# Values of a pair between the scores and the transposes on TensorE, in a gated cross-attention layer

## The edit

In each turn the call of `values(p, j)` moves from behind the transposes, projections and small products to just behind the scores. In the very first turn it stays where it was. The orders of the other engines are as before.

```diff
@@ -1460,6 +1460,8 @@
                     p = 8 * b + j
                     if not (last and j >= PAIRS - AHEAD):
                         scores(p + AHEAD, (j + AHEAD) % PAIRS, b + (j + AHEAD) // PAIRS)
+                    if not (first and j == 0):
+                        values(p, j)
                     for h in range(2):
                         if not (last and j == PAIRS - 1):
                             transpose_probs(p + 1, h, (2 * j + 2 + h) % SLOTS)
@@ -1492,7 +1494,8 @@
                             rest_product()
                         if j == REST_AT + 1:
                             rest_everywhere()
-                    values(p, j)
+                    if first and j == 0:
+                        values(p, j)
                     if last and j > 0:
                         last_projection(j - 1)
                     if j == 0 and not last:
```

## The computation

```python
q = layernorm(x) @ Wq + bq ; k = ctx @ Wk + bk ; v = ctx @ Wv + bv     # 16 heads of 64
scores = where(causal or mask, -1e30, q k^T / 8)
attn = softmax(scores)
x = x + tanh(g_xattn) * ((attn @ v) @ Wo + bo)
e = argmax(layernorm(x) @ Wr + br)            # expert of a token
x = x + tanh(g_ffn) * sum_i(relu(x_i @ W1[i] + b1[i]) @ W2[i] + b2[i]) # x_i: layernorm(x), zero where e != i
```

## The kernel as it stood

| | us |
|---|---|
| median of 3 runs | 379.8 (379.69 to 380.9) |
| the profiled execution, its own time | 377.89 |
| the profiled execution, its span in the trace | 376.1 |

### Its profile

The page is one execution under the profiler, slowest core; times in us unless marked ns, Lnnn a source line. Parts: engine busy times, 40 slices in busy tenths (PEclk is TensorE's granted clock), DMA queues, the critical chain, the costliest instruction groups (busy, mean ns, idle before and its releaser), DMA issues.

```text
span 376.1 us, 11208 instructions
## 1 busy us (share of the span) xinstructions
PE 356.8 (95%) x2829; PEld 287.4 (76%) x2829; DVE 280.2 (74%) x1303; ACT 246.1 (65%) x905; POOL 191.6 (51%) x367
## 2 busy tenths in 40 slices
PE   5999998999999999999999999999999988969993
PEld 3777777778877787788778778877786766969993
DVE  4789992989588959886987789588957585766772
ACT  3686783876587767775876587578754446645662
POOL 7255552466446635663367346635653532135754
PEclk9999999999999999999999999999999998998998
DMA  6699220002000200020002000300006704022420
GB/s 212 184 330 296 91 89 0 3 3 89 29 0 0 87 28 0 0 87 28 0 0 101 14 0 0 129 0 0 0 28 270 294 3 127 10 84 79 123 78 12
DMA packets 21402, 27.34 MB, mean 73 GB/s; under 512 B 3625, under 2 KB 16757, under 8 KB 21376
## 3 DMA queue, kind: packets, MB, share of 16 engines
q1 hardware_dynamic: 19776, 23.85, 19.6%
q0 software_dynamic: 1504, 3.16, 2.5%
q10 hardware_dynamic: 96, 0.03, 0.0%
HBM read 18.48 MB, written 9.01 MB: 73 GB/s over the span
## 4 chain that ended last, share of the span: by engine, by line
PE 81%; DVE 8%; DMA 3%; issue 3%; ACT 2%; DVEq 0%; POOLq 0%; ACTq 0%; POOL 0%; SPq 0%
PE ps_kv L1232 16%; PE ps_o L1232 15%; PE ps_s L1232 13%; PE ps_t L1335 11%; PE ps_w L1232 10%; PE ps_q L1232 8%; PE ps_t L1232 5%; DVE masked L790 2%; DVE prob_T L809 1%; DMA out<-tile_out,tile_in 1%; DMA tile_in<-sorted_rows 1%; ACT prob L559 1%; DVE stats L750 1%; PE ps_w L1367 1%; DMA sorted_rows<-rows,slot_i 1%
## 5 line engine op out<-in xcount | busy, mean ns | idle before, releaser
L432 POOL TENSOR_SCALAR prob<-prob,row_inv 128x128 f32<-128x128 f32 (+1 forms) x256 | 104.7, 429 | 135.6 <-DVE row_inv L803 135.5
L559 ACT ACTIVATE prob<-masked,neg_max 128x128 f32<-128x128 f32 (+1 forms) x256 | 113.4, 444 | 65.4 <-DVE neg_max L790 65.2
L790 DVE CUSTOM_DVE_ANT_0 masked<-ps_s,mask_now 128x128 f32<-128x128 f32 (+1 forms) x256 | 78.6, 353 | 23.6 <-PE ps_s L1232 19.4
L809 DVE COPY prob_T<-ps_t 128x384 f32<-128x384 f32 x128 | 67.4, 548 | 2.2 <-PE ps_t L1335 2.1
L1232 PE MATMUL ps_s<-k_T,q_T 64*128 64x128 f32 (+1 forms) x512 | 59.6, 351 | 0.0
L1335 PEld LDWEIGHTS ps_t<-ident,prob 128*128 128x128 f32 x384 | 41.6, 142 | 21.1 <-issue 16.5
L1335 PE MATMUL ps_t<-ident,prob 128*128 128x128 f32 x384 | 56.8, 284 | 0.3 <-DVE prob_T L809 0.3
L1232 PE MATMUL ps_o<-prob_T,v_nat 128*64 128x256 f32 (+1 forms) x512 | 56.4, 341 | 0.0
L559 ACT ACTIVATION_READ_ACCUMULATOR prob<-masked,neg_max 128x1 f32 x256 | 47.8, 187 | 0.0
L1232 PEld LDWEIGHTS ps_o<-prob_T,v_nat 128*64 128x64 f32 x512 | 31.4, 137 | 17.6 <-issue 3.1
L1232 PEld LDWEIGHTS ps_s<-k_T,q_T 64*128 64x128 f32 x512 | 33.8, 188 | 10.1 <-issue 8.7
(11 more groups left out here) (198 smaller groups left out, 562.5 us busy)
## 6 DMA issues: line engine op xcount, KB each, us to landing
ctx_buf<-in_ctx SPq DMA_DIRECT2D x8, 768.0 KB
sorted_rows<-pad_rows SPq DMA_DIRECT2D x8, 642.5 KB, 4.5
tile_in<-sorted_rows SPq DMA_DIRECT2D x24, 128.5 KB, 2.1
packs<-in_L_ffn_W SPq DMA_DIRECT2D x1, 2048.0 KB
packs<-in_L_ffn_W SPq DMA_DIRECT2D x8, 256.0 KB
nat<-in_ctx SPq DMA_DIRECT2D x8, 128.0 KB, 2.8
nat<-in_x SPq DMA_DIRECT2D x1, 768.0 KB, 8.9
w_in<-in_L_xattn_Wk SPq DMA_DIRECT2D x2, 256.0 KB, 4.2
```

Source lines behind the costliest of these rows:

```text
L432: g.tensor_scalar(prob[:, slot, lo:hi], prob[:, slot, lo:hi], row_inv[:, slot, t:t + 1], 1.0, ALU.mult, ALU.mult).then_inc(prob_ready, 1)
L559: s.activation(prob[:, slot, lo:hi], masked[:, slot % 2, lo:hi], ACT.Exp, bias=neg_max[:, slot, t:t + 1], scale=-1.0, accum_out=row_sum[:, ...
L790: v.tensor_tensor_reduce(out=masked[:, slot % 2, lo:hi], in0=ps_s[slot % 2][:, lo:hi], in1=mask_now[:, lo:hi], scale=-SCALE, scalar=FLOOR, ...
L809: v.tensor_copy(prob_T[:, slot % TSLOTS, :], ps_t[slot % 2][:, 0:W3]).then_inc(probT_kept, 1)
```

## Forecast, written ahead of the run

TensorE alone was taken to set the pace, with new waits for ScalarE's o_T copy: 2.2 us times seven batches, 15.4 us, plus about 2 us in the last batch; 379.8 + 17.4 = 397 us, between 387 and 407 us.

## Timing with the edit

The edit cost 4.7% of the run time.

With the values moved up the kernel takes 397.72 us (median of 10 runs, 397.16 to 398.87); the kernel before, run beside it on the same chip, takes 379.74 us. The ratio is 1.047, 95% interval 1.0451 to 1.0489: 18.0 us slower. The profiled execution has a span of 395.3 us.

What follows compares the result with a forecast made beforehand.

Steps and rivals of the forecast that it cites:

- Main cause: Before each pair's values: TensorE, busy 40.00 of 40 us, gains nothing and waits for ScalarE's o_T copy; slower, chance 0.92.
- The self-renewing wait: Pairs with nothing between k/v products and next scores: o_T ready at 173.83 against 173.48, so 0.35 us, recurring.
- the handover: Between the o_T copy's end and the values' start: adds to the 0.35 us wait; no size given.
- The size of a batch: Waits for o_T in pairs 1 to 7: 2.2 us a batch, times seven batches 15.4 us.
- with the same matmuls in another order, only TensorE's waits can change: All of TensorE's reordered products: only what TensorE waits for can change; no separate size given.
- The last batch: No projections there; values come soon behind the prob_T copies where the scores have run out: about 2 us lost.
- 15.4 + 2: Whole kernel: 15.4 us of waits in seven batches plus about 2 us in the last, 17.4 us slower.

## Afterwards

### Why the prediction was right, and which terms were off

The prediction was 397 us between 387 and 407, slower with 0.92; measured were 397.7 us.

**Main cause.** The prediction said that TensorE, busy without a gap, had nothing to gain from earlier values and would wait for ScalarE's o_T copy, which frees the bank of the values. The waits came: 23.6 us of waits for ScalarE's o_T copy in 43 places, none of which the kernel before has. With the o_T copy alone moved ahead of the q, k and v copies on ScalarE, and TensorE left in the changed order, the kernel took 378.3 us against 379.6 us for the kernel before beside it. The transposes and projections come as late behind the scores in that kernel as in the changed one. So the loss is the mismatch of two orders, not the new place of the values. The Trainium skill, page "TensorE: Matmul & The Clock Gate", section "Architectural detail: the array is 16× 32×32, not 1× 128×128", says that ScalarE and VectorE are strict FIFO; the trace agrees: an o_T copy whose values had ended at 194.79 us waited behind copies that could not start before 196.94.

**That lateness of other work could be the cause.** The transposes and projections come 0.87 us later in each turn. They did so too with the o_T copy moved ahead, at 378.3 us. With the values put behind the transposes instead, the projections were as late and 14 of the 18 us came back (383.9 us). So it is not.

**The self-renewing wait.** The prediction said that where no small products stand between the k/v products and the scores, the o_T copy ends 1.09 us and more behind the products and the wait repeats: 0.35 us plus the handover. In turns 3, 4, 5 and 7 the trace has a wait of this kind, most clearly before turn 3: ScalarE idle for 0.91 us until the products end, and the values 0.15 us behind the copy's end. In the turns with the longest waits it is otherwise. Before turns 2 and 6 the k/v products had ended, and ScalarE came without a pause from exponentials that ended late through the q, k and v copies; before turn 1 there are no k and v copies, and the o_T copy follows directly on the exponentials. These three turns hold 2.13 of the 3.52 us of waits in a loop batch. So this step holds in part: the copy's place behind other work of ScalarE is what counts, and the end of the products sets it only in some turns.

**The size of a batch: a right net sum of two wrong terms.** The prediction had waits of 2.2 us a batch (0.35, 0.75, 0.3, 0.2, 0.1, 0.4, 0.1 us for turns 1 to 7) and took seven batches alike. Counted as the time that the values start later than 0.86 us behind the scores, they are 0.55, 0.84, 0.54, 0.29, 0.16, 0.74 and 0.40, together 3.52 us. The handover of 0.15 us, left out of each, explains about 1 us of the difference. But a loop batch grew only from 36.32 to 38.85 us, by 2.53, as the starts of two output projections in a row show (kernel before, then changed kernel):

```profile
167.55 3.84 PE L1232 MATMUL ps_w<-wo_s,o_T 128*128 128x128 f32 x32
...
203.86 3.84 PE L1232 MATMUL ps_w<-wo_s,o_T 128*128 128x128 f32 x32
```

```profile
179.79 3.74 PE L1232 MATMUL ps_w<-wo_s,o_T 128*128 128x128 f32 x32
...
218.65 3.74 PE L1232 MATMUL ps_w<-wo_s,o_T 128*128 128x128 f32 x32
```

The step that missed is the claim that, with the same matmuls in another order, only TensorE's waits can change: without its waits the changed order is about 1.0 us a batch shorter. The kernel with the o_T copy moved ahead says the same: its batch takes 36.11 us with 0.79 us of late values in it, so 35.3 us without them. By turns, 0.15, 0.15 and 0.18 us come from turns 0, 3 and 4, where small products had stood between values and scores, and 0.2 us from around the output projection, which had stood there too; 0.2 and 0.14 us come from turns 1 and 7, where the q product had come late behind the transposes. These last two were short waits that the kernel before already had while it showed TensorE busy for 40.00 of 40 us.

**What saves it.** Scores use 64 rows of the array, values 64 columns, and all other products of a loop batch the full 128 x 128. The turns fit a price of nearly 0.1 us for each change between full products and the 64-wide ones: with the values behind the transposes, turns 5 and 6 have two such changes more and take 0.20 and 0.19 us more without a wait. They fit as well a price of 0.15 to 0.2 us for every change of shape, the one from values to scores counted. The Trainium skill, page "TensorEngine Tiling (Array Packing)", section "Key Properties", says that changing the tiling mode drains TensorE; the rows agree in that the weights of a group load 0.11 us ahead of its start behind a group of its own shape and only with its start behind one of another, values to scores included. But a kernel with the small products moved out from between values and scores showed the price in two turns (-0.15 and -0.19 us) and lost it in three others to waits for copies of ScalarE and VectorE, and its time did not fall (379.7 against 379.1 us). The price is thus read from traces and not isolated.

**The last batch.** The prediction added 2 us; measured from the start of the last output projection in the loop to the start of the kernel's last o_T product it fell from 41.12 to 39.47 us, by 1.65. This term has the wrong sign, though its size is uncertain: with the old order there the same stretch took 40.38 us in the kernel with the small products moved and 42.58 us in the one with the values moved up in all batches but the last. The new waits were foreseen well (0.56 us for o_T, 2.05 us for prob_T), but the values now fill the 0.97 us in which TensorE had waited for the experts' rest. In this execution the clock also stays at 2.4 GHz in a stretch where it had been 0.62 of it; that one follows from the other is not shown. With the values moved up in the last batch alone the kernel took 0.9963 of the time before (0.9936 to 0.999).

**The sum in the profiled executions.** Up to the first output projection +3.9 us (0.75 of it before the first values), batches 1 to 6 +16.0 (3.3 of it in batch 1, 2.5 to 2.6 in each other one), last batch -1.65, the experts' stage behind it +1.0: 19.2 us of span. The prediction's 15.4 + 2 met the measured 18.0 because the waits that it missed, the faster order and the last batch cancel. The direction was reasoned; that the number came so close was luck.

### What to carry to other kernels

When one engine's work moves up, look at where the copy that frees its output stands in the *other* engine's order. It comes when everything ahead of it in that order has come, and a copy placed behind another product's copies can inherit that product's end. Move both orders together, or not at all: here the same TensorE order cost 18.0 us with ScalarE's order as it was, and with one copy moved the kernel took 0.993 of the time before. On an engine without a gap, price a move by the gap from the producer's start to the copy's end at the new place, and add the handover (0.15 us here) to each.

### What the runs showed of the hardware

- A change of shape between groups of TensorE products costs time without a wait: a q product takes 0.53 us behind values (64 columns) and 0.43 behind transposes (full array), and values start 0.81 us behind the start of transposes, a q product 0.71. The q product also takes 0.53 or 0.54 us behind transposes where it starts late (0.74, 0.80 or 0.93 us behind their start), so part of this is the price of any start without weights loaded ahead.
- A wait of TensorE costs about 0.07 us more than the listed idle time: scores are listed with 0.93 us, but without a wait the next group starts 0.86 us behind their start.
- Waits of TensorE of up to about 0.2 us may not appear in its list of waits and are seen as a late start of a group (0.93 us instead of 0.74 behind the transposes' start) and in the timeline of its weight loads, which names what ended them (0.29 us, VectorE's q copy). A stretch with 40.00 of 40 us busy can hold such waits.
- In the last batch TensorE waited for 0.96 to 0.97 us in three kernels. In a stretch of 4 us that began about 2 to 3 us later, the clock was 0.62 in one execution, 0.50 (1.2 GHz) in another and 1.00 in the third, with the small products moved. So the fall does not follow each such wait.
